# The last two keys done once per batch for all pairs of heads, and masks and sums of both heads in one GpSimd instruction

**Profile.** How to read it: one execution, slowest core, us unless ns; L and a number is a source line. 1 busy time by engine, 2 the same in 40 slices (tenths; PEclk the granted TensorE clock), 3 DMA queues, 4 the chain that set the end, 5 groups by cost and what they waited for, 6 DMA issues and landing times.

```text
span 757.4 us, 19929 instructions
## 1 busy us (share of the span) xinstructions
PE 722.6 (95%) x6538; PEld 536.1 (71%) x6538; DVE 525.1 (69%) x1003; ACT 469.6 (62%) x811; POOL 443.0 (58%) x1175
## 2 busy tenths in 40 slices
PE   4699999999999999999999999999999999999993
PEld 3476777877777776867778777777768776787673
DVE  6646655788657886688667886578766886558537
ACT  4546767477656767477674676567674776646531
POOL 4236675467655676457764676556764577646850
PEclk9779999999999999999999999999999999999996
DMA  6600000000100001000010001000010000000010
GB/s 152 109 2 1 18 1 3 1 3 1 37 7 0 1 0 43 0 0 1 1 43 0 0 1 42 1 0 1 0 43 0 0 1 0 30 2 1 2 29 15
DMA packets 16238, 11.19 MB, mean 15 GB/s; under 512 B 1562, under 2 KB 15402, under 8 KB 16092
## 3 DMA queue, kind: packets, MB, share of 16 engines
q1 hardware_dynamic: 15534, 8.80, 4.5%
q0 software_dynamic: 640, 1.69, 1.2%
HBM read 8.32 MB, written 2.16 MB: 14 GB/s over the span
## 4 chain that ended last, share of the span: by engine, by line
PE 82%; DVE 9%; ACT 3%; POOL 2%; issue 2%; DMA 0%; DVEq 0%; SPq 0%; POOLq 0%; ACTq 0%
PE ps_scores L883 23%; PE ps_heads L902 15%; PE ps_work L931 10%; PE ps_work L946 8%; PE ps_work L829 7%; PE ps_work L830 6%; PE ps_work L831 6%; PE ps_work L914 5%; DVE qn L1259 2%; PE ps_work L912 2%; ACT k_hi L664 1%; PE ps_work L968 1%; DVE g_h L1301 1%; DVE g_h L1304 1%; PE ps_scores L1071 1%
## 5 line engine op out<-in xcount | busy, mean ns | idle before, releaser
L528 POOL TENSOR_SCALAR_AFFINE_SELECT probs<-probs 128x128 f32<-128x128 f32 (+1 forms) x512 | 120.7, 272 | 248.6 <-ACT probs L626 247.0
L626 ACT ACTIVATE probs<-ps_scores 128x1024 f32<-128x1024 f32 (+2 forms) x192 | 170.0, 886 | 78.8 <-PE ps_scores L883 78.2
L552 POOL TENSOR_TENSOR added<-added,probs 128x258 f32<-128x258 f32 (+2 forms) x384 | 167.0, 441 | 20.1
L902 PE MATMUL ps_heads<-probs,v_sb 128*64 128x512 f32 (+4 forms) x1280 | 156.8, 388 | 0.4 <-POOL probs L528 0.4
L902 PEld LDWEIGHTS ps_heads<-probs,v_sb 128*64 128x64 f32 x1280 | 82.1, 136 | 81.1 <-issue 70.3
L542 POOL TENSOR_TENSOR added<-probs 128x386 f32<-128x386 f32 x128 | 115.2, 921 | 0.0
L883 PE MATMUL ps_scores<-q_hi,k_hi 64*128 64x512 f32 (+4 forms) x640 | 104.6, 323 | 0.1
L649 ACT ACTIVATE r_s<-ps_work 128x512 f32<-128x512 f32 x64 | 38.3, 598 | 106.5 <-PE ps_work L914 106.4
L1242 DVE TENSOR_REDUCE ss<-sq 128x16 f32<-128x1024 f32 x64 | 78.0, 1218 | 27.8 <-ACT sq L638 27.7
L883 PE MATMUL ps_scores<-q_lo,k_hi 64*128 64x512 f32 (+4 forms) x640 | 93.8, 289 | 0.0
L883 PE MATMUL ps_scores<-q_hi,k_lo 64*128 64x512 f32 (+4 forms) x640 | 93.4, 288 | 0.0
(11 more groups left out here) (176 smaller groups left out, 1406.2 us busy)
## 6 DMA issues: line engine op xcount, KB each, us to landing
x_in<-in_L_attn_x_dram SPq DMA_DIRECT2D x8, 256.0 KB, 3.1
x<-in_L_attn_x_dram SPq DMA_DIRECT2D x8, 256.0 KB, 3.0
out_dram<-g_s SPq DMA_DIRECT2D x7, 256.0 KB, 2.4
heads<-in_L_attn_Wkv_dram SPq DMA_DIRECT2D x2, 512.0 KB, 5.0
k_rows<-in_krows_dram POOLq DMA_DIRECT2D x2, 493.9 KB, 13.7
heads<-in_L_attn_Wq_dram SPq DMA_DIRECT2D x1, 512.0 KB, 6.5
wout_sb<-in_L_attn_Wout_dram SPq DMA_DIRECT2D x1, 512.0 KB, 9.3
k_rows<-in_krows_dram POOLq DMA_DIRECT2D x2, 164.6 KB, 8.1
```

What stands on the lines that cost most here:

```text
L528: last = pool.affine_select(out=tk, in_=tk, compare_op=ALU.is_ge, fill=0.0, base=0, pattern=[[1, width]], channel_multiplier=-1)
L552: pool.tensor_tensor(a[:, at:], a[:, at:], p[:, PCOL[kt]:PCOL[kt] + QN[kt]], ALU.add) \
L626: act.activation(probs_sb[v % 2][:, :, p0:p0 + CW[j]], ps_scores[:, k % 4:k % 4 + 2, 0:CW[j]], ACT.Exp) \
L902: mm = pe.matmul(ps_heads[HALF[half], Q0[kt]:], v_sb[:, kt, h0:h0 + DH], probs[u % 2][half][:, PCOL[kt]:PCOL[kt] + QN[kt]], start=(kt == 0 ...
```

**Old kernel.**

- median of 3 runs: 755.29 us (753.64 to 759.3)
- the profiled execution: 759.05 us, its span 757.4 us
- busy: PE (matmuls): 722.6 us, 95%
- busy: DVE (VectorE): 525.1 us, 69%
- busy: ACT (ScalarE): 469.6 us, 62%
- busy: POOL (GpSimd): 443.0 us, 58%
- mean granted TensorE clock: 0.98

**Reference program.**

```python
k = concat([null_k, k]); v = concat([null_v, v])      # 514 keys, 512 queries
q = l2norm(q) * q_scale; k = l2norm(k) * k_scale
sim = q @ k.T * 8 + slopes * -abs(jcol - irow)        # irow = 2 .. 513
sim = where(triu(ones, k=3), -max, sim)               # query i sees keys 0 .. i + 2
out = (softmax(sim) @ v) @ Wout
x = x + layernorm(attention(layernorm(x)))
x = x + layernorm(quantised_linear(layernorm(x)))
```

**Patch.** The fifth key tile goes (`KT` is 4), with its scores, its mask, its addition and its weighing in each pair. The last two keys and queries of each pair are copied by GpSimd (`copy_ends`) into small tiles; with the last pair's last chunk of scores, TensorE makes the scores of all eight pairs' ends (16 keys by 16 queries, per head), ScalarE takes their exponential, GpSimd clears all but the two by two blocks on the diagonal and what the mask hides (`mask_ends`), TensorE weighs and sums them (`weigh_ends`), and VectorE corrects the last two columns of `heads` (`fix_ends`). Value tiles 0 and 1 move from step 7 to step 5, and 2 and 3 from step 0 of their batch to step 7 of the one before. GpSimd's masks and additions take both heads of a pair in one instruction. In the diff below, 8 leading blanks of indented lines are left out.

```diff
-KT = (N + NNULL + 127) // 128
-KCOLS = KT * 128
+KT = N // 128
...
-MIDDLE = {0: [("v0", 2)], 1: [("y", 0)], 2: [("v1", 0)], 3: [("v1", 2)], 4: [("xT", 0)], 6: [("xd", 0)],
-  7: [("v0", 0)]}
+MIDDLE = {0: [("ce", 0)], 1: [("y", 0)], 2: [("v1", 0)], 3: [("v1", 2)], 4: [("xT", 0)], 5: [("v0", 0)],
+  6: [("xd", 0)], 7: [("v0", 2)]}
 END_FIRST = {0: [("e", 0), ("u0", 0), ("u0", 1)], 3: [("e", 1)]}
-LATE = {0: [("v0", 3)], 1: [("y", 1)], 2: [("v1", 1)], 3: [("v1", 3)], 4: [("xT", 1)], 6: [("f", 0)], 7: [("v0", 1)]}
+LATE = {1: [("y", 1)], 2: [("v1", 1)], 3: [("v1", 3)], 4: [("xT", 1)], 5: [("v0", 1)], 6: [("f", 0)], 7: [("v0", 3)]}
...
 probs_sb = [sb(f"probs{s}", [128, 2, PW]) for s in range(2)]
 probs = [[t[:, h, :] for h in range(2)] for t in probs_sb]
-added = [[sb(f"added{s}{h}", [128, QN[1]]) for h in range(2)] for s in range(2)]
+added = [sb(f"added{s}", [128, 2, QN[1]]) for s in range(2)]
 heads = sb("heads", [128, PAIRS, N])
...
+    def load_ends(c):
+        for k in range(2):
+            sp.wait_ge(v_ends_out[k], 16)
+        if c.first:
+            sp.wait_ge(cleared, 3)
+        if not c.first:
+            sp.wait_ge(ends_fixed, c.b)
+        for n in range(NNULL):
+            sp.dma_start(v_end[n:ENDS:NNULL, :], v_ends[bass.ds(c.b, 1), n].rearrange("b (u d) -> (b u) d", d=2 * DH)) \
+                .then_inc(v_ends_in, 16)
     def load_x1(b):
...
     def mask(c, u, j):
-        for half in range(2):
-            p = probs[u % 2][half]
-            wait_apart(pool, exped, c.b * (PAIRS * 2 * NC) + (u * NC + j) * 2 + half + 1, pool_waited)
-            if j == 0:
-                pool.affine_select(out=p[:, 0:Q0[1]], in_=p[:, 0:Q0[1]], compare_op=ALU.is_ge, fill=0.0,
-                                   base=NNULL, pattern=[[1, Q0[1]]], channel_multiplier=-1)
-            for kt in CHUNKS[j]:
-                if kt > 0:
-                    width = min(128, QN[kt])
-                    tk = p[:, PCOL[kt]:PCOL[kt] + width]
-                    last = pool.affine_select(out=tk, in_=tk, compare_op=ALU.is_ge, fill=0.0,
-                                              base=0, pattern=[[1, width]], channel_multiplier=-1)
-            if j == 1:
-                last.then_inc(masked_early, 1)
-            if j == NC - 1:
-                last.then_inc(masked, 1)
+        p = probs_sb[u % 2]
+        wait_apart(pool, exped, c.b * (PAIRS * 2 * NC) + (u * NC + j) * 2 + 2, pool_waited)
+        if j == 0:
+            pool.affine_select(out=p[:, :, 0:Q0[1]], in_=p[:, :, 0:Q0[1]], compare_op=ALU.is_ge, fill=0.0,
+                               base=NNULL, pattern=[[0, 2], [1, Q0[1]]], channel_multiplier=-1)
+        for kt in CHUNKS[j]:
+            if kt > 0:
+                width = min(128, QN[kt])
+                tk = p[:, :, PCOL[kt]:PCOL[kt] + width]
+                last = pool.affine_select(out=tk, in_=tk, compare_op=ALU.is_ge, fill=0.0,
+                                          base=0, pattern=[[0, 2], [1, width]], channel_multiplier=-1)
+        if j == 1:
+            last.then_inc(masked_early, 1)
+        if j == NC - 1:
+            last.then_inc(masked, 1)
+    def copy_ends(c, u):
+        wait_apart(pool, work_evacuated[TURN], c.n("qT", u) + 1, pool_waited)
...
+        for dst, src in ((qe_hi, q_hi[u % 2][:, N - NNULL:]), (qe_lo, q_lo[u % 2][:, N - NNULL:]),
+                         (ke_hi, k_hi[:, u, N:]), (ke_lo, k_lo[:, u, N:])):
+            last = pool.tensor_copy(dst[:, u, :], src)
+        last.then_inc(ends_copied, 1)
+    def mask_ends(c, b):
+        wait_apart(pool, ends_exped, b + 1, pool_waited)
+        p = p_end[:].rearrange("p h u q -> p h (u q)")
+        pool.affine_select(out=p, in_=p, compare_op=ALU.is_ge, fill=0.0, base=0,
+                           pattern=[[0, 2], [-2, PAIRS], [0, NNULL]], channel_multiplier=1).then_inc(ends_masked, 1)
+        wait_apart(pool, ends_masked, b * 2 + 1, pool_waited)
+        pool.affine_select(out=p, in_=p, compare_op=ALU.is_ge, fill=0.0, base=0,
+                           pattern=[[0, 2], [2, PAIRS], [1, NNULL]], channel_multiplier=-1).then_inc(ends_masked, 1)
...
-        for half in range(2):
-            p, a = probs[u % 2][half], added[u % 2][half]
-            pool.wait_ge(masked_early, c.pair(u) * 2 + half + 1)
-            pool.tensor_tensor(a[:], p[:, Q0[1]:N], p[:, PCOL[1]:PCOL[1] + QN[1]], ALU.add).then_inc(adding, 1)
+        p, a = probs_sb[u % 2], added[u % 2]
+        pool.wait_ge(masked_early, c.pair(u) + 1)
+        pool.tensor_tensor(a[:], p[:, :, Q0[1]:N], p[:, :, PCOL[1]:PCOL[1] + QN[1]], ALU.add).then_inc(adding, 1)
     def add_rest(c, u):
-        for half in range(2):
-            p, a = probs[u % 2][half], added[u % 2][half]
-            pool.wait_ge(masked, c.pair(u) * 2 + half + 1)
-            for kt in range(2, KT):
-                at = Q0[kt] - Q0[1]
-                pool.wait_ge(adding, c.pair(u) * 6 + half * 2 + kt)
-                pool.tensor_tensor(a[:, at:], a[:, at:], p[:, PCOL[kt]:PCOL[kt] + QN[kt]], ALU.add) \
-                    .then_inc(adding if kt < KT - 1 else summed, 1)
+        p, a = probs_sb[u % 2], added[u % 2]
+        pool.wait_ge(masked, c.pair(u) + 1)
+        for kt in range(2, KT):
+            at = Q0[kt] - Q0[1]
+            pool.wait_ge(adding, c.pair(u) * 2 + kt - 1)
+            pool.tensor_tensor(a[:, :, at:], a[:, :, at:], p[:, :, PCOL[kt]:PCOL[kt] + QN[kt]], ALU.add) \
+                .then_inc(adding if kt < KT - 1 else summed, 1)
...
                 mask(c, u - 1, 2)
                 add_rest(c, u - 1)
+            if u == 0 and not c.first:
+                mask_ends(c, c.b - 1)
+            copy_ends(c, u)
             mask(c, u, 0)
...
         if j == 0 and c.behind(u - 2):
             act.wait_ge(work_filled[TURN], c.n("sum", u - 2) + 1)
+        if v == PAIRS - 1 and j == NC - 1:
+            act.activation(p_end[:].rearrange("p h u q -> p h (u q)"),
+                           ps_scores[:, k % 4:k % 4 + 2, AT_END:AT_END + ENDS], ACT.Exp).then_inc(ends_exped, 1)
         act.activation(probs_sb[v % 2][:, :, p0:p0 + CW[j]], ps_scores[:, k % 4:k % 4 + 2, 0:CW[j]], ACT.Exp) \
...
                     mm = pe.matmul(o, kk[rows[half], :], qq[u % 2][rows[half], Q0[kt]:],
                                    start=(n == 0), stop=(n == len(parts) - 1))
-                    if kt == CHUNKS[j][-1] and n == len(parts) - 1:
+                    if kt == CHUNKS[j][-1] and n == len(parts) - 1 and not with_ends:
                         mm.then_inc(scored, 1)
             at += QN[kt]
+        if with_ends:
+            pe.wait_ge(ends_copied, c.pair(PAIRS - 1) + 1)
+            parts = list(zip((ke_hi, ke_lo, ke_hi, ke_rows), (qe_hi, qe_hi, qe_lo, qe_rows),
+                             (HALF, HALF, HALF, BIAS)))
+            for n, (kk, qq, rows) in enumerate(parts):
+                for half in range(2):
+                    mm = pe.matmul(ps_scores[:, (k + half) % 4, AT_END:AT_END + ENDS],
+                                   kk[rows[half], :, :].rearrange("p u n -> p (u n)"), qq[rows[half], :, :].rearrange("p u q -> p (u q)"),
+                                   start=(n == 0), stop=(n == len(parts) - 1))
+                    if n == len(parts) - 1:
+                        mm.then_inc(scored, 1)
     def weigh(c, u):
         k = c.pair(u)
-        pe.wait_ge(masked, 2 * k + 2)
-        if c.first and u == 0:
-            pe.wait_ge(ends_low, 1)
-        if u % 4 == 0 and not c.first:
-            pe.wait_ge(v_ends_in[u // 4], c.b * 16)
+        pe.wait_ge(masked, k + 1)
         if c.behind(u - 1):
...
                                start=(kt == 0), stop=(kt == KT - 1))
         mm.then_inc(weighted, 1)
+    def weigh_ends(c, b, o):
+        pe.wait_ge(ends_masked, b * 2 + 2)
+        pe.wait_ge(v_ends_in, b * 32 + 32)
+        for half in range(2):
+            p = p_end[:, half].rearrange("p u q -> p (u q)")
+            pe.matmul(o[HALF[half], 0:ENDS], v_end[:, DH * half:DH * half + DH], p, start=True, stop=True)
+            mm = pe.matmul(o[HALF[half], ENDS:2 * ENDS], ones, p, start=True, stop=True)
+        return mm
     def sums(c, u):
         o = use_work(c, "sum", u)
-        pe.wait_ge(summed, c.pair(u) * 2 + 2)
+        pe.wait_ge(summed, c.pair(u) + 1)
         for half in range(2):
             pe.matmul(o[HALF[half], 0:Q0[1]], ones, probs[u % 2][half][:, 0:Q0[1]], start=True, stop=True)
         for half in range(2):
-            mm = pe.matmul(o[HALF[half], Q0[1]:], ones, added[u % 2][half][:], start=True, stop=True)
+            mm = pe.matmul(o[HALF[half], Q0[1]:], ones, added[u % 2][:, half, :], start=True, stop=True)
         mm.then_inc(work_filled[TURN], 1)
...
     def project_out(c, k):
         pe.wait_ge(headed, c.pair(0))
+        if k == 1:
+            pe.wait_ge(ends_fixed, c.b)
         o = use_work(c, "y", k)
...
             if what == "e":
                 end_values(c, t)
+            if what == "ce":
```

(132 more changed lines are left out.)

1 line of the change is left out of this document (removed).

**After the run.** Change in run time: +0.68%.

| | before | changed |
|---|---|---|
| median | 755.29 us (753.64 to 759.3, 9 runs) | 762.17 us (757.02 to 762.62, 9 runs) |
| ratio over all runs, 95% interval | | 1.0068 [1.0046, 1.0091] |
| span of the profiled execution | 757.4 us | 761.0 us |
| busy PE / DVE / ACT / POOL | 722.6 / 525.1 / 469.6 / 443.0 us | 717.7 / 566.2 / 470.5 / 371.5 us |

The change was forecast at 745 us. The medians lie 6.9 us apart, and the ratio over all runs says 0.7% slower, about 5 us. PE does 5 us less and waits more; GpSimd does 71 us less; VectorE is busy 41 us longer. About 31 us of these 41 are instructions that the change adds (the copies into `r_end` take 12.4 us, those on `end_ws` nearly all the rest); the other 10 us are old instructions, which on balance take longer, and they are the line to look at.

A forecast was written before the change was run, and what follows sets the result against it. TensorE was taken to bound the kernel nearly everywhere: 755.3 us - 16.6 (removed pair work) + 4 (correction) + 2 (end) = 744.7 us. Predicted 745 us, 738 to 752 in 8 cases of 10; faster by over 1% 0.64.

The forecast's parts named there:

- TensorE bounds the kernel, never waits in a steady pair, and what leaves its queue leaves the time: Nearly everywhere: TensorE makes 82% of the chain that ended last, so work removed from its queue in a pair shortens the time.
- 0.26 us a pair are saved: In each of 64 pairs: eight two-column score matmuls 0.15 us, two weighings 0.11 us; 16.6 us gone in all.
- The correction costs 0.5 us a batch: Once in each of 8 batches: eight small score matmuls and four small fp32 ones, 4 us in all.
- The end costs 2 us: At the kernel's end: a copy, six dependent VectorE operations and one output tile's eight matmuls where two stood add 2 us.
- GpSimd's fewer, wider operations move nothing on TensorE's path: In each pair: GpSimd's masks and sums are done before TensorE asks for them, so merging them was counted as nothing.
- The moved value tiles cost the same: Value tiles made in other steps of the batch: no change in cost, counted as nothing.
- The small copies and the fix fit into VectorE's idle time: Small VectorE copies, and the fix in step 1 of the batch, should fit into idle time; no cost counted.
- The way to the other side, 764 us: At each batch's start: correction chained over four engines holds TensorE up 2 to 3 us; slower by over 1% given 0.08.

**Why the prediction was wrong.**

It said 745 us, faster. Measured were 762.17 us against 755.29; over all runs the changed kernel is 0.68% slower. The parts of the difference, per steady batch (one in the middle of the eight, read from the timeline of PE; 88.22 us before), each taken from two runs that differ in that part alone: leaving out the two-column tile -1.16, doing its keys once per batch +1.14, moving the value tiles +0.18, GpSimd instructions of both heads +0.57, together +0.73 us (88.95). The parts depend on each other: the GpSimd instructions cost 0.45 us in the kernel before and 0.68 us with the value tiles in their old places, and moving the tiles costs 0.07 us beside long GpSimd instructions.

In the profiled executions, 3.6 us apart (761.0 and 757.4 us), six steady batches make 4.3 us. Around them, two value tiles are made in the first batch (1.5 us more) and no longer in the last (1.6 us less), the end from the last pair's q transposes to the statistics takes 0.3 us more, the savings of the last pairs included, and what follows took 0.9 us less, at a mean granted clock of 0.79 against 0.68. The medians lie further apart than that; this rest is not split up.

**Two causes make the outcome. No time was gained, because the correction (1.14 us a batch) costs what the removed tile was worth (1.16 us). Time was lost, because GpSimd's longer additions held VectorE up, and VectorE TensorE: this is the main cause of the kernel being slower.** The kernel before with nothing but two-head GpSimd instructions took 760.14 us, 1.0053 times before; the changed kernel with its additions one head at a time again took 754.19 us, 0.9988 times before, which is no difference. The mechanism is in the rows: a VectorE instruction with its two operands in the on-chip buffer (SBUF) that met a GpSimd addition of 1.56 us took 2.01 us; meeting only the last 0.17 us of a mask, it took 0.71; both times it ended 0.54 us after the GpSimd instruction. The Trainium skill, page "SBUF — State Buffer", section "Who interferes with whom", states it as a rule: the two engines share a port pair, whoever starts first holds it for the whole instruction, and a VectorE instruction with two inputs in SBUF, or in a two-port mode, waits; one with at most one such input, outside these modes, does not. The traces agree: `heads<-ps_heads,r_s`, with one input in PSUM, took 682 and 681 ns. From the rule it follows that a longer GpSimd instruction makes a longer wait.

Against the forecast of 745 us the steps weigh otherwise. An estimate, with the steady batch's price taken eight times: 16.6 us were to be saved and 9.3 were, 7.3 short; the correction was to cost 4 us and cost 9.1, 5.1 more; GpSimd's longer instructions 4.6 and the moved value tiles 1.4 us, both counted as nothing. That is 18.4 us where the time came out 17.2 us above the forecast.

Point by point:

- *TensorE bounds the kernel, never waits in a steady pair, and what leaves its queue leaves the time.* True of steps 2, 3 and 4, which fell by 0.16 to 0.18 us each. In steps 5 and 6, where the quantisation fills VectorE's queue, TensorE already waited before the change, 0.25 and 0.23 us a batch: without the fifth tile and without any correction step 5 still took 9.41 us, as before, and step 6 fell by 0.08 us only.
- *0.26 us a pair are saved.* This step failed, and is the largest part of the distance to 745. With tile and correction both left out a batch fell from 88.22 to 87.06 us, 0.145 us a pair. The weighings of two columns were worth 0.09 us and the scores 0.08 us, where 0.11 and 0.15 were counted: of the 0.18 us from the first small score matmul to the transposes, over half is the gap ahead of the transposes and stays.
- *The correction costs 0.5 us a batch.* This step failed too: with GpSimd's instructions of one head and the value tiles in their old places it cost 1.14 us. The scores of the ends were priced like the small ones that went, 0.02 to 0.05 us each; a pair of them takes 0.11 us and the eight 0.49 us, and 0.51 us of waiting for a bank was not in the sum at all. That wait is there only where a value tile stands behind the correction's sums; with the tiles moved, as in the changed kernel, step 0 has no wait.
- *The end costs 2 us.* From the last weighing to the statistics it cost 2.6 us: the eight fp32 matmuls of the last tile took 2.07 us where about 1 us was counted. A row's count is of instructions, and such a matmul is two: sixteen stand in that row, and the ten that had covered 1.17 us were five matmuls. On the other side, the six of the eight that are new there left the projection ahead of it, which fell by 1.3 us; that was not counted.
- *GpSimd's fewer, wider operations move nothing on TensorE's path.* This step failed, and it is what made the kernel slower than before: 0.57 us a batch. It looked only at whether GpSimd's results come in time, which they do; it did not look at which VectorE instructions run beside the additions.
- *The moved value tiles cost the same.* With GpSimd's instructions narrow they cost 0.18 us a batch more: the wait in step 0 goes, but steps 5 and 6 get work where VectorE is late.
- *The small copies and the fix fit into VectorE's idle time.* They did with short GpSimd instructions (step 1 takes 16.02 us, against 16.23 before) and not with long ones (16.40 us), since the fix's own instructions wait for the additions. Of the 0.57 us a batch, 0.38 us are here.
- *The way to the other side, 764 us: the correction's chain of engines holds TensorE up by 2 to 3 us a batch.* The figure is near what came by luck. Where the value tiles stood behind the correction it held TensorE up by 0.51 us a batch, and in the changed kernel, at the batch's start, by nothing.

**What to carry to other kernels.**

Before merging instructions on GpSimd, list the VectorE instructions that run beside them with operands in the on-chip buffer, and see in the rows how long one waits when it meets one: merging lengthens that wait, even where it cuts GpSimd's busy time (443.0 to 371.5 us here) and GpSimd has slack. Read the price of a small matmul from the spacing of one with the same stationary width, not with the same number of moving columns. And when the work of many small pieces is gathered into one, count the bank that it passes through: who empties it, and behind what.

**What the runs showed of the hardware.**

The wait on GpSimd falls on small instructions as on large ones: a 128x16 multiplication took 768 ns on average in the changed kernel, 470 ns with masks and additions of one head; its twin, which starts when the addition has all but ended, took 165 ns. The wait is counted as busy time, so such a row looks slow and not blocked.

Small matmuls are spaced by their stationary operand. The scores of two columns against two stationary columns followed each other by 0.03 us a pair, those of the ends against 128 stationary columns by 0.11 us (0.07 us after the first pair), though they have only 16 moving columns; and with 130 moving columns against 128 stationary ones the spacing is 0.11 us as well. Timeline of PE in the changed kernel:

```profile
383.24 0.28 PE L931 MATMUL ps_scores<-q_hi,k_lo 64*128 64x130 f32 x2
383.35 0.28 PE L931 MATMUL ps_scores<-q_lo,k_hi 64*128 64x130 f32 x2
383.46 0.28 PE L931 MATMUL ps_scores<-q_rows,k_rows 41*128 41x130 f32 x2
...
383.65 0.26 PE L944 MATMUL ps_scores<-qe_hi,ke_lo 64*128 64x16 f32 x2
383.77 0.26 PE L944 MATMUL ps_scores<-qe_lo,ke_hi 64*128 64x16 f32 x2
383.88 0.26 PE L944 MATMUL ps_scores<-qe_rows,ke_rows 41*128 41x16 f32 x2
384.07 0.66 PE L998 MATMUL ps_work<-ident,qn 128*128 128x128 f32 x4
```

The weight loads differ in the same direction: 187 ns for 64x128, 83 ns for 64x2. Of the 128 stationary columns only 16 hold keys; whether a tile of 16 columns would bring the spacing down was not tried.
